# A DLRM tower on one core: samples of a quadrant side by side in zT, the tenth table gathered for one tile of four, the last layer 1 in two PSUM banks

## The chip, the core and the metric

The kernel runs on one core of a Trainium2 chip. A core has five engines with queues of their own: TensorE (PE, which multiplies; PEld is its loading of weights), VectorE (DVE), ScalarE (ACT), GpSimd (POOL) and SyncE (SP, which here only issues transfers). They wait for one another through semaphores. SBUF is the working memory and PSUM, in banks, is where PE writes. The metric is the device time of one execution, in microseconds (us); lower is better.

## The reference

Each of 512 samples has one dense vector of 128 numbers and one row of each of 26 tables. The inner products of all pairs of these 27 vectors (351 of them), with the dense vector behind them, go through three layers. All of it is in float32.

```python
e = jnp.stack([tbl_0[ids[:, 0]], ..., tbl_25[ids[:, 25]]], axis=1)     # 512 x 26 x 128
T = jnp.concatenate([r_dense[:, None, :], e], axis=1)                  # 512 x 27 x 128
Z = jnp.einsum('bnd,bmd->bnm', T, T)
z = Z[:, iu0, iu1]                                                     # the pairs above the diagonal
h = jnp.concatenate([z, r_dense], axis=1)                              # 512 x 479
h = jnp.maximum(h @ W_top1 + b_top1, 0.0)                              # 512
h = jnp.maximum(h @ W_top2 + b_top2, 0.0)                              # 256
y = h @ W_top3
```

Ten of the tables have 1000 rows ("small"), the other sixteen 1250 to 125000 ("large").

## The kernel before

The samples are cut into four tiles (NT) of 128. Everything meets in `vec`, which holds for each sample its 27 vectors turned by 90 degrees (the 128 numbers across the partitions), with the last three of the 27 repeated, in 32 places.

**How vectors come in.** The ten small tables are picked: DVE makes one-hot matrices of the ids (`one_hot`, L413), splits each table into three bf16 parts (`split`, L402 and L405), and PE multiplies part by one-hot for all 512 samples at once (`pick_rows`, L261, L266, L271: 3 x 8 passes a table); ACT copies the result from PSUM to `vec` (`keep_pick`). The tenth pick has a bank of its own, pG, and is made in two pieces, for tile 0 (128 columns) ahead of tile 0's pair products and for tiles 1 to 3 (384 columns) behind them. The large tables are gathered row by row with indirect transfers from POOL's queue (L227, 64 of them); PE transposes chunks of four tables (`turn`, L244) into one of two banks, pT[0] and pT[1], and ACT copies them to `vec` (`keep`). The dense vectors are loaded as rows, transposed by PE after pick 0 (L337), and copied by ACT to `dnT` and to two places of `vec`.

**What is done per tile.** `dots(t)` (L288) makes all pair products of a tile in 64 multiplications, 128 passes, into pZ, two samples of each half tile at a time. A quadrant is 32 partitions of pZ and holds 32 of the samples. `spread_even` on ACT and `spread_odd` on DVE (L422, L424, L427; copies under a mask) put the products of each quadrant into `zT`, where they lie as layer 1 wants them; the samples of a quadrant are every second column there. DVE takes a quadrant when ACT is through with it. Then `layer1_dense` (L300) and `layer1` (L310) sum into pH, `relu1` on ACT (L480) gives h1, `layer2` (L322 for the bias, L325) sums into pG, and `layer3` on DVE (L433) finishes the tile. pZ is also the place of picks 0 to 8, so `dots(0)` waits until those are copied, and `dots(t)` waits until DVE is through with tile t-1.

**What sets the order.** It is written out by hand, engine by engine. On PE: nine picks with turns of tiles 0 and 1 behind them (`behind`), the tenth pick around `dots(0)`, and then, tile by tile, products, layers, and turns of tiles 2 and 3 (`filling`) in the gaps. A turn waits until ACT has copied the chunk before the last from its bank.

The lines around the change on ACT, where the order within a tile is fixed:

```python
            for t in range(1, NT + 1):
                for u, c in filling(t - 1):
                    keep(u, c)
                if t < NT:
                    spread_even(t)
                relu1(t - 1)
```

Of the kernel before, what the change touches and what calls it, by code (L numbers as in the profile page):

```python
# [19 lines left out]
HR = 8  # L20
# [11 lines left out]
C1 = N1 // P  # L32
TC = 4
# [40 lines left out]
def build(nc, ids, ids_small, take, dense, small, tables, w1z, w1d, w2, b2, w3, out):  # L74
    chunks = [list(range(f, min(f + TC, NL))) for f in range(0, NL, TC)]
    NC = len(chunks)

    with ExitStack() as ctx:
# [9 lines left out]
        idx = sb("idx", [P, NT, NL], I32)  # L88
# [3 lines left out]
        dn = sb("dn", [P, NT, D])  # L92
        rows = sb("rows", [P, NT, NL, D])
# [11 lines left out]
        h2 = sb("h2", [P, N2])  # L105
# [5 lines left out]
        b2_s = sb("b2_s", [1, N2])  # L111
        ones = sb("ones", [1, P])

# [3 lines left out]
        pH = ps("pH", [P, C1, P])  # L117
        pG = ps("pG", [P, B])
# [20 lines left out]
        got = [[sem(f"got{t}_{c}") for c in range(NC)] for t in range(NT)]  # L139
# [24 lines left out]
        sum2 = sem("sum2")  # L164
        y_done = sem("y_done")

        def turn_of(t, c):

            return 1 + t * NC + c

        def behind(o):

            if o == 0:
                return []
            first = [(0, c) for c in range(NC) if min(c + 1, 4) == o]
            return first + [(1, c) for c in range(NC) if min(NH - 4 + (c + 1) // 2, NH - 2) == o]

        def filling(t):

            if t == 0:  # L180
                return [(2, 0)]
            if t == 1:
                return [(2, c) for c in range(1, NC)]
            if t == 2:
                return [(3, c) for c in range(NC)]
            return []
# [3 lines left out]
        @block.sync  # L190
        def _(sp):
            sp.dma_start(idx[:, :, :], ids).then_inc(ids_in, 16)
            sp.dma_start(raw[:, 0, 0:HEAD, :], small[0][:, 0:HEAD, :]).then_inc(head_in, 16)
            sp.dma_start(raw[:, 0, HEAD:HR, :], small[0][:, HEAD:HR, :]).then_inc(raw_in[0], 16)
            for o in range(1, NH):
                sp.dma_start(ids_all[:, o:o + 1, :],
                             ids_small[:, o:o + 1, :].broadcast_to([P, 1, B])).then_inc(ids_all_in[o], 16)
                if o >= RAW:

                    sp.wait_ge(picked, (o - RAW) * HR + 1)  # L200
                sp.dma_start(raw[:, o % RAW, :, :], small[o]).then_inc(raw_in[o % RAW], 16)
# [6 lines left out]
            sp.dma_start(b2_s[:, :], b2).then_inc(small_in, 16)  # L208
            sp.dma_start(w3_s[:, :], w3.broadcast_to([P, N2])).then_inc(small_in, 16)

            sp.wait_ge(y_done, NT)
            sp.dma_start(out, y[:, :]).then_inc(stored, 16)
            sp.wait_ge(stored, 16)

        @block.gpsimd
        def _(pool):
            pool.memset(ident[:, :], 1.0).then_inc(id_zero, 1)
            pool.wait_ge(id_zero, 1)
            pool.affine_select(out=ident[:, :], in_=ident[:, :], compare_op=ALU.is_equal, fill=0.0, base=0,
                               pattern=[[-1, P]], channel_multiplier=1).then_inc(id_done, 1)  # L220
            pool.iota(row_s[:, :], pattern=[[1, HR]], base=0, channel_multiplier=HR,
                      allow_small_or_imprecise_dtypes=True).then_inc(rows_done, 1)
            pool.wait_ge(ids_in, 16)
            for t in range(NT):
                for c in range(NC):
                    for f in chunks[c]:
                        pool.indirect_dma_start(  # L227
                            rows[:, t, f, :], None, tables[f],
                            bass.IndirectOffsetOnAxis(ap=idx[:, t, f:f + 1], axis=0)).then_inc(got[t][c], 16)

        @block.tensor
        def _(pe):
            def turn(t, c):
                n = turn_of(t, c)

                pe.wait_ge(got[t][c], 16 * len(chunks[c]))
                if n == 2:

                    pe.wait_ge(dense_kept, 1)
                elif n > 2:  # L240

                    pe.wait_ge(kept, n - 2)
                for k, f in enumerate(chunks[c]):
                    last = pe.transpose(pT[n % 2][:, k, :], rows[:, t, f, :], ident[:, :])  # L244
                last.then_inc(turned, 1)

            def pick_rows(o, a, b):

                if 4 <= o < NH - 1 and a == 0:

                    pe.wait_ge(pick_kept, o - 3)
# [22 lines left out]
            def dots(t):  # L274

                pe.wait_ge(kept, turn_of(t, NC - 1))
                if t == 0:

                    pe.wait_ge(pick_kept, NH)
                else:  # L280
                    if t == 1:
                        pe.wait_ge(pick_kept, NH + 1)

                    pe.wait_ge(spread, t * Q)
# [6 lines left out]

            def layer1_dense(t):
                if t == 0:
                    pe.wait_ge(w1_in, 32)
                    pe.wait_ge(dense_kept, 1)
                else:

                    pe.wait_ge(act1, t)
                for n in range(C1):
                    pe.matmul(pH[:, n, :], w1d_s[:, n * P:(n + 1) * P], dnT[:, t * P:(t + 1) * P],  # L300
                              start=(n == 0), stop=False, skip_group_check=True)

            def layer1(t):
# [4 lines left out]
                for n in range(C1):  # L308
                    for j in range(NJ):
                        last = pe.matmul(pH[:, n, :], w1z_s[:, j, n * P:(n + 1) * P], zT[:, t, j, :],  # L310
                                         start=False, stop=(j == NJ - 1), skip_group_check=True)
                last.then_inc(sum1, 1)

            def layer2(t):
                if t == 0:
                    pe.wait_ge(small_in, 48)

                    pe.wait_ge(pick_kept, NH + 1)
                else:

                    pe.wait_ge(y_done, t)
                pe.matmul(pG[:, 0:N2], ones[:, :], b2_s[:, :], start=True, stop=False)  # L322
                pe.wait_ge(act1, t + 1)
                for k in range(C1):
                    last = pe.matmul(pG[:, 0:N2], h1[:, k, :], w2_s[:, k, :], start=False, stop=(k == C1 - 1))  # L325
# [6 lines left out]
            for o in range(NH - 1):  # L332
                pick_rows(o, 0, B)
                if o == 0:
                    pe.wait_ge(dense_in, 16)
                    for t in range(NT):
                        last = pe.transpose(pT[0][:, t, :], dn[:, t, :], ident[:, :])  # L337
                    last.then_inc(turned, 1)
# [8 lines left out]
            dots(1)  # L347
            layer1(0)
            for t, c in filling(1):
                turn(t, c)  # L350
            layer2(0)
            dots(2)
            layer1_dense(1)
            layer1(1)
            for t, c in filling(2)[:3]:
                turn(t, c)
            layer2(1)
            for t, c in filling(2)[3:]:
                turn(t, c)
            dots(3)  # L360
            layer1_dense(2)
            layer1(2)
            layer2(2)
            layer1_dense(3)
            layer1(3)
            layer2(3)

        def product_part(t, q, g, odd):
# [3 lines left out]
            first = H * (q // 2) + q % 2  # L372
            to = zT[QP * g:QP * g + r, t, :, first:first + H - 1:2]
# [4 lines left out]
        def third_part(t, q):  # L378
            g = Q - 1
            c = NV * (q % 2) + NR + 1  # L380
            first = H * (q // 2) + q % 2
            to = zT[QP * g:QP * (g + 1), t, 0:NX, first:first + H - 1:2]
# [8 lines left out]
        def _(dve):  # L391
# [37 lines left out]
            def layer3(t):  # L429
# [3 lines left out]
                dve.scalar_tensor_tensor(h2[:, :], pG[:, 0:N2], 0.0, w3_s[:, :], ALU.max, ALU.mult,  # L433
# [17 lines left out]
        def _(act):  # L451
# [3 lines left out]
            def keep(t, c):  # L455
                n = turn_of(t, c)
                act.wait_ge(turned, n + 1)
                s, w = NH - 2 + c * TC, len(chunks[c])
# [8 lines left out]
            def spread_even(t):  # L467
                act.wait_ge(dotted, t + 1)
                for q in range(Q):
# [5 lines left out]
            def relu1(t):  # L475
# [4 lines left out]
                act.activation(h1[:, :, :], pH[:, :, :], ACT.Relu).then_inc(act1, 1)  # L480
# [3 lines left out]
            for o in range(NH - 1):  # L484
# [6 lines left out]
                if o == 0:  # L491
                    act.wait_ge(turned, 1)
                    of = pT[0][:, :, :].rearrange("p t b -> p (t b)")
                    copy(dnT[:, :], of)
                    to = copies(2)
                    copy(to, of.unsqueeze(2).broadcast_to(to.shape)).then_inc(dense_kept, 1)
                for t, c in behind(o):
                    keep(t, c)
            act.wait_ge(picked, NH * HR)
            keep_pick(NH - 1, 0, 1)  # L500
            act.wait_ge(ones_done, 1)
            spread_even(0)
            act.wait_ge(picked, (NH + 1) * HR)
# [69 lines left out]
```

## Time and profile before

| | us |
|---|---|
| runs shown: median (lowest to highest) of 3 | 122.0 (121.73 to 123.19) |
| the profiled execution: its time | 121.8 |
| its span, first to last instruction | 120.0 |
| PE busy | 107.6 |
| DVE busy | 81.1 |
| POOL busy | 61.5 |
| ACT busy | 42.4 |
| mean granted clock of TensorE, share of full | 0.986 |

Busy time of PE includes passes that wait in its pipeline, so a busy share is not a measure of what it could do. "Chain" below means the chain of work that ended last, followed back from the last instruction; its pieces have a start and a length, both in us from the start of the span. A float32 multiplication is two passes, so 64 multiplications show as x128.

### The profile page before, as it was taken

Reading aid. Unit: us, or ns where it says so; the run is one execution under the profiler, and the core shown is the slowest. Engines: PE = TensorE matmul, PEld = TensorE weight load, DVE = VectorE, ACT = ScalarE, POOL = GpSimd, SP = SyncE. Lnnn points to the kernel's source line nnn. Section 1 sums busy time; section 2 is a strip of 40 time slices with the busy share of each in tenths; the row PEclk is TensorE's granted clock in tenths of the full one; section 3 lists DMA queues with packets and bytes.
Section 4 is the critical chain, followed back from the end, with each engine's and each line's share of the span. In section 5 each row is a group of like instructions: output and inputs, shape, how many; then the busy total and the mean of one; then the engine's idle time right before and its main releaser. Section 6 shows DMA issues by size and latency. Waiting matters only on the chain.

```text
span 120.0 us, 2530 instructions
## 1 busy us (share of the span) xinstructions
PE 107.6 (90%) x1028; PEld 74.7 (62%) x1028; DVE 81.1 (68%) x190; ACT 42.4 (35%) x98; POOL 61.5 (51%) x71
## 2 busy tenths in 40 slices
PE   5999999999999999999899719994999798998792
PEld 5735454545454454545796519983899568977670
DVE  4599999999999999990006970089606980199401
ACT  4001955314050304151409800298009821491010
POOL 2577767777677776777767777677000000000000
PEclk9999999999999999999999995899999999999999
DMA  2899956647382889211222212121000000000000
GB/s 55 248 352 391 339 154 193 197 120 231 99 253 77 279 312 300 68 53 44 66 49 53 56 44 71 49 57 55 22 5 0 3 0 5 0 5 0 0 0 1
DMA packets 6622, 12.92 MB, mean 108 GB/s; under 512 B 1873, under 2 KB 3922, under 8 KB 6610
## 3 DMA queue, kind: packets, MB, share of 16 engines
q1 hardware_dynamic: 4418, 8.43, 21.1%
q0 software_dynamic: 2048, 4.20, 12.7%
q10 hardware_dynamic: 144, 0.13, 0.5%
q8 instruction: 8, 0.13, 0.4%
q14 instruction: 4, 0.03, 0.1%
HBM read 12.75 MB, written 0.00 MB: 106 GB/s over the span
## 4 chain that ended last, share of the span: by engine, by line
PE 72%; DVE 12%; ACT 11%; issue 2%; POOL 0%; DVEq 0%; ACTq 0%; POOLq 0%
PE pZ L288 14%; PE pZ L261 14%; PE pZ L266 13%; PE pZ L271 13%; ACT zT L453 8%; DVE zT L424 7%; PE pG L325 5%; PE pT L244 4%; PE pT L331 3%; PE pH L310 2%; DVE zT L422 2%; DVE zT L427 2%; ACT vec L453 2%; ACT h L480 1%; PE pG L322 1%
## 5 line engine op out<-in xcount | busy, mean ns | idle before, releaser
L227 POOL DMA_INDIRECT rows<-tbl,idx x64 | 60.7, 949 | 21.8 <-issue 19.2
L413 DVE TENSOR_SCALAR hot<-ids_all,row_s 128x512 bf16<-128x512 int16 x80 | 26.2, 397 | 1.6 <-DMA ids_all<-ids_small 1.6
L453 ACT ACTIVATE vec<-pZ 128x512 f32<-128x512 f32 (+1 forms) x9 | 11.5, 1276 | 38.4 <-PE pZ L271 38.4
L422 DVE COPY_PREDICATED zT<-take_s,pZ 32x96 f32<-32x96 int32 x16 | 5.9, 369 | 27.2 <-ACT zT L453 26.8
L453 ACT ACTIVATE zT<-pZ 30x96 f32<-30x96 f32 x64 | 15.9, 249 | 23.4 <-PE pZ L288 22.5
L288 PE MATMUL pZ<-vec 128*64 128x54 f32 x512 | 17.3, 234 | 4.7 <-DVE zT L427 3.5
L288 PEld LDWEIGHTS pZ<-vec 128*64 128x64 f32 x512 | 16.9, 149 | 5.7 <-issue 4.8
L261 PE MATMUL pZ<-hot,raw 128*128 128x512 bf16 x72 | 18.3, 401 | 0.0
L424 DVE COPY_PREDICATED zT<-take_s,pZ 30x96 f32<-30x96 int32 x48 | 17.6, 366 | 0.9
L266 PE MATMUL pZ<-hot,rest 128*128 128x512 bf16 x72 | 17.0, 379 | 0.0
L271 PE MATMUL pZ<-hot,low 128*128 128x512 bf16 x72 | 17.0, 379 | 0.0
L402 DVE TENSOR_TENSOR rest<-raw 128x1024 f32<-128x1024 f32 x10 | 12.7, 1268 | 0.0
L453 ACT ACTIVATE vec<-pT 128x512 f32<-128x512 f32 (+1 forms) x17 | 11.4, 689 | 3.2 <-PE pT L244 3.2
L405 DVE TENSOR_TENSOR low<-rest 128x1024 bf16<-128x1024 f32 x10 | 12.2, 1225 | 0.3
L271 PEld LDWEIGHTS pZ<-hot,low 128*128 128x128 bf16 x72 | 7.0, 98 | 8.5
L266 PEld LDWEIGHTS pZ<-hot,rest 128*128 128x128 bf16 x72 | 7.0, 98 | 8.6 <-DVE rest L402 0.3
L310 PE MATMUL pH<-zT,w1z_s 128*128 128x128 f32 x96 | 11.6, 277 | 0.8 <-DVE zT L427 0.8
L261 PEld LDWEIGHTS pZ<-hot,raw 128*128 128x128 bf16 x72 | 7.4, 103 | 7.7 <-DVE hot L413 0.7
L310 PEld LDWEIGHTS pH<-zT,w1z_s 128*128 128x128 f32 x96 | 11.0, 192 | 1.0 <-DVE zT L427 1.0
L244 PE MATMUL pT<-ident,rows 128*128 128x128 f32 x64 | 9.2, 273 | 2.6 <-ACT vec L453 2.6
L244 PEld LDWEIGHTS pT<-ident,rows 128*128 128x128 f32 x64 | 7.5, 140 | 4.5 <-issue 3.0
L325 PE MATMUL pG<-w_s,h 128*128 128x256 f32 x32 | 8.0, 392 | 0.6 <-ACT h L480 0.5
(31 smaller groups left out, 51.3 us busy)
## 6 DMA issues: line engine op xcount, KB each, us to landing
raw<-small SPq DMA_DIRECT2D x9, 512.0 KB, 3.4
ids_all<-ids_small SPq DMA_DIRECT2D x9, 128.0 KB, 4.8
rows<-tbl,idx POOLq DMA_INDIRECT x64, 2.6
w1z_s<-w1z SPq DMA_DIRECT2D x1, 768.0 KB, 6.5
w_s<-w SPq DMA_DIRECT2D x1, 512.0 KB
raw<-small SPq DMA_DIRECT2D x1, 384.0 KB, 3.8
dn<-dense SPq DMA_DIRECT2D x1, 256.0 KB, 5.9
w1d_s<-w1d SPq DMA_DIRECT2D x1, 256.0 KB, 4.3
```

The lines of the kernel that those rows point to most:

```text
L227: pool.indirect_dma_start(rows[:, t, f, :], None, tables[f], bass.IndirectOffsetOnAxis(ap=idx[:, t, f:f + 1], axis=0)).then_inc(got[t][c], 16)
L244: last = pe.transpose(pT[n % 2][:, k, :], rows[:, t, f, :], ident[:, :])
L261: pe.matmul(pick(o)[:, a:b], upper(raw[:, o % RAW, k, :]), hot[:, n % RING, a:b], start=(k == 0), stop=False)
L266: pe.matmul(pick(o)[:, a:b], upper(rest[:, o % 2, k, :]), hot[:, n % RING, a:b], start=False, stop=False)
L271: pe.matmul(pick(o)[:, a:b], low[:, o % 2, k, :], hot[:, n % RING, a:b], start=False, stop=(k == HR - 1)).then_inc(picked, 1)
L288: last = pe.matmul(pZ[H * c:H * (c + 1), p, 0:2 * NV].rearrange("m (h n) -> m h n", h=2), v.rearrange("d h n -> d (h n)"), v[:, :, 0:NV], ...
L310: last = pe.matmul(pH[:, n, :], w1z_s[:, j, n * P:(n + 1) * P], zT[:, t, j, :], start=False, stop=(j == NJ - 1), skip_group_check=True)
L325: last = pe.matmul(pG[:, 0:N2], h1[:, k, :], w2_s[:, k, :], start=False, stop=(k == C1 - 1))
L402: dve.tensor_tensor(rest[:, o % 2, :, :], raw[:, o % RAW, :, :], upper(raw[:, o % RAW, :, :]), ALU.subtract).then_inc(rest_done, 1)
L413: dve.tensor_scalar(hot[:, n % RING, :], ids_all[:, o, :], row_s[:, k:k + 1], None, ALU.is_equal).then_inc(hot_done, 1)
L424: dve.copy_predicated(*product_part(t, q, g, 1))
L453: return act.activation(to, of, ACT.Copy)
```

## The change

There are six edits.

1. The samples of a tile are put into `vec` in another order (`paired`, on the host, for the ids; for the dense vectors in ACT's copies), so that a quadrant's 32 samples are neighbouring columns of `zT`: `first:first + H - 1:2` becomes `q * NP:(q + 1) * NP`.
2. The dense vectors are transposed on the host and loaded straight into `dnT`; PE's transposes and ACT's copy to `dnT` go, and ACT fills the two places of `vec` with two copies.
3. The tenth small table is gathered for tile 0, as a seventeenth field, and picked for tiles 1 to 3 only. The chunk sizes of the tiles become a table.
4. For tiles 0 to 2 the bias of layer 2 is no longer a multiplication by ones on PE: DVE adds it (a new instruction in `layer3`), and layer 2 of the next tile waits for that instruction instead of the end of `layer3`.
5. PE's order within a tile: `layer1_dense(t)` moves ahead of `dots(t + 1)`, the turns move together, and ACT runs `relu1` ahead of the last quadrant of `spread_even`.
6. Layer 1 of tile 3 sums into pT[0] and pT[1] instead of pH, two of its four column blocks in each; its Relu is two instructions, and layer 2 starts on the first half.

```diff
+FIELDS = [list(range(t > 0, NL + 1)) for t in range(NT)]
+SIZES = [[4, 4, 4, 4, 1], [4, 4, 4, 4], [4, 4, 4, 4], [4, 4, 4, 3, 1]]
...
+        pL = [pT[i][:, 0:C1 // 2, :] for i in range(2)]
...
+            return {0: [(2, 0), (2, 1)], 1: [(2, 2), (2, 3), (3, 0)], 2: [(3, c) for c in range(1, len(CHUNKS[3]))]}[t]
...
-                    sp.dma_start(dn[:, :, :], dense.rearrange("(p t) d -> p t d", t=NT)).then_inc(dense_in, 16)
+                    sp.dma_start(dnT[:, :], dense).then_inc(dense_in, 16)
...
             def dots(t):
-                pe.wait_ge(kept, turn_of(t, NC - 1))
+                pe.wait_ge(kept, turned_of(t))
                 if t == 0:
-                    pe.wait_ge(pick_kept, NH)
+                    pe.wait_ge(dense_kept, 1)
+                    pe.wait_ge(pick_kept, NH - 1)
...
+            def sums(t, n):
+                if t == NT - 1:
+                    return pL[n // 2][:, n % 2, :], n % 2 == 0
+                return pH[:, n, :], n == 0
...
             def layer2(t):
...
-                    pe.wait_ge(y_done, t)
-                pe.matmul(pG[:, 0:N2], ones[:, :], b2_s[:, :], start=True, stop=False)
+                    pe.wait_ge(shifted, t)
+                last_tile = t == NT - 1
+                if last_tile:
+                    pe.matmul(pG[:, 0:N2], ones[:, :], b2_s[0:1, :], start=True, stop=False)
                 pe.wait_ge(act1, t + 1)
                 for k in range(C1):
+                    if last_tile and k == C1 // 2:
+                        pe.wait_ge(act1, t + 2)
...
-            pick_rows(NH - 1, 0, P)
             dots(0)
             pick_rows(NH - 1, P, B)
-            layer1_dense(0)
             for t, c in filling(0):
                 turn(t, c)
...
+            layer1_dense(0)
+            for t in range(1, NT):
+                dots(t)
+                layer1(t - 1)
+                if t < NT - 1:
+                    for u, c in filling(t):
+                        turn(u, c)
+                    layer2(t - 1)
+                    layer1_dense(t)
+            layer1_dense(NT - 1)
+            layer2(NT - 2)
+            layer1(NT - 1)
+            layer2(NT - 1)
...
             def layer3(t):
...
+                if t < NT - 1:
+                    dve.tensor_tensor(h2[:, 0, :], of, b2_s[:, :], ALU.add).then_inc(shifted, 1)
+                    dve.wait_ge(shifted, t + 1)
...
-            for t in range(1, NT + 1):
-                for u, c in filling(t - 1):
-                    keep(u, c)
-                if t < NT:
-                    spread_even(t)
-                relu1(t - 1)
+            for t, c in filling(0):
+                keep(t, c)
+            for t in range(1, NT):
+                spread_even(t, range(Q - 1))
+                relu1(t - 1)
+                spread_even(t, range(Q - 1, Q))
+                if t < NT - 1:
+                    for u, c in filling(t):
+                        keep(u, c)
+            relu1(NT - 1)
```

PE around the products of tile 0 and up to those of tile 2, before (in these rows hot is a one-hot, raw, rest and low are the three parts of a table, rows are gathered rows; x counts multiplications):

```order
L244 MATMUL pT0<-ident,rows 128x128 x4
L261 MATMUL pG<-hot,raw 128x128 x8
L266 MATMUL pG<-hot,rest 128x128 x8
L271 MATMUL pG<-hot,low 128x128 x8
L288 MATMUL pZ<-vec 64x54 x64
```

And now, in the same place:

```order
L241 MATMUL pT0<-ident,rows 128x128 x4
L286 MATMUL pZ<-vec 64x54 x64
L258 MATMUL pG<-hot,raw 128x384 x8
L263 MATMUL pG<-hot,rest 128x384 x8
L268 MATMUL pG<-hot,low 128x384 x8
L241 MATMUL pT1<-ident,rows 128x128 x4
L241 MATMUL pT0<-ident,rows 128x128 x4
L305 MATMUL pH<-dnT,w1d_s 128x128 x4
L286 MATMUL pZ<-vec 64x54 x64
```

The 24 multiplications with 128 columns are gone, and a second turn stands ahead of layer 1's dense part.

PE from the products of tile 1 to those of tile 2, before:

```order
L288 MATMUL pZ<-vec 64x54 x64
L310 MATMUL pH<-zT,w1z_s 128x128 x12
L244 MATMUL pT0<-ident,rows 128x128 x4
L244 MATMUL pT1<-ident,rows 128x128 x4
L244 MATMUL pT0<-ident,rows 128x128 x4
L322 MATMUL pG<-b2_s,ones 128x256
L325 MATMUL pG<-w2_s,h1 128x256 x4
L288 MATMUL pZ<-vec 64x54 x64
```

And now:

```order
L286 MATMUL pZ<-vec 64x54 x64
L315 MATMUL pH<-zT,w1z_s 128x128 x12
L241 MATMUL pT1<-ident,rows 128x128 x4
L241 MATMUL pT0<-ident,rows 128x128 x4
L241 MATMUL pT1<-ident,rows 128x128 x4
L336 MATMUL pG<-w2_s,h1 128x256 x4
L305 MATMUL pH<-dnT,w1d_s 128x128 x4
L286 MATMUL pZ<-vec 64x54 x64
```

The bias multiplication has gone from ahead of layer 2, and layer 1's dense part has come in behind it.

PE from the products of tile 3 to the end, now (before, the dense part, layer 1 and layer 2 of tile 2 and then those of tile 3 followed one another, each with its bias):

```order
L286 MATMUL pZ<-vec 64x54 x64
L315 MATMUL pH<-zT,w1z_s 128x128 x12
L305 MATMUL pT0<-dnT,w1d_s 128x128 x2
L305 MATMUL pT1<-dnT,w1d_s 128x128 x2
L336 MATMUL pG<-w2_s,h1 128x256 x4
L315 MATMUL pT0<-zT,w1z_s 128x128 x6
L315 MATMUL pT1<-zT,w1z_s 128x128 x6
L330 MATMUL pG<-b2_s,ones 128x256
L336 MATMUL pG<-w2_s,h1 128x256 x4
```

Layer 1's dense part of tile 3 now stands ahead of layer 2 of tile 2, and the last layer 1 fills pT0 first and pT1 after it.

## Rows read from the trace of the kernel before

**Rows 1.** The page's slices: busy tenths in 40 slices of 3 us, and the granted clock.
```profile
PE   5999999999999999999899719994999798998792
...
DVE  4599999999999999990006970089606980199401
...
PEclk9999999999999999999999995899999999999999
```

**Rows 2.** The chain in order of time: start, length, what (engine, tile, line).
```profile
11.66 0.44 PE pT L337 x4
...
57.03 0.45 PE pG L261 x8
...
58.94 3.96 PE pZ L288 x128
...
71.68 5.50 PE pZ L288 x128
```

**Rows 3.** Timeline from 78 us: start, length, engine, line, operation, count, idle before.
```profile
85.40 0.30 DVE L427 COPY_PREDICATED zT<-take_s,pZ 32x64 f32<-32x64 int32 x1
...
103.45 1.16 PE L300 MATMUL pH<-dnT,w1d_s 128*128 128x128 f32 x8
...
104.45 2.84 PE L310 MATMUL pH<-zT,w1z_s 128*128 128x128 f32 x24
```

**Rows 4.** The chain between the products of tiles 1 and 2.
```profile
82.02 0.50 ACT vec L453
...
83.28 0.62 PE pG L322 x2
83.90 1.93 PE pG L325 x8
```

**Rows 5.** Groups by line and form: busy us, mean ns of one, idle before.
```profile
L227 POOL DMA_INDIRECT rows<-tbl,idx x64 | 60.7, 949 | 21.8 <-issue 19.2 <-DMA idx<-ids 2.6
...
L402 DVE TENSOR_TENSOR rest<-raw 128x1024 f32<-128x1024 f32 x10 | 12.7, 1268 | 0.0
L453 ACT ACTIVATE zT<-pZ 30x96 f32<-30x96 f32 x48 | 12.0, 249 | 23.2 <-PE pZ L288 22.5
...
L422 DVE COPY_PREDICATED zT<-take_s,pZ 32x96 f32<-32x96 int32 x16 | 5.9, 369 | 27.2 <-ACT zT L453 26.8
...
L427 DVE COPY_PREDICATED zT<-take_s,pZ 32x64 f32<-32x64 int32 x16 | 4.8, 298 | 0.2
...
L453 ACT ACTIVATE vec<-pT 128x1024 f32<-128x1024 f32 x1 | 1.9, 1947 | 0.0
...
L453 ACT ACTIVATE vec<-pG 128x384 f32<-128x384 f32 x1 | 0.9, 854 | 0.0
...
L453 ACT ACTIVATE vec<-pG 128x128 f32<-128x128 f32 x1 | 0.4, 384 | 0.3 <-PE pG L271 0.3
```

**Rows 6.** Timeline around three waits of PE: for ACT, for DVE, for ACT.
```profile
56.63 1.06 ACT L453 ACTIVATE vec<-pZ 128x512 f32<-128x512 f32 x1 [4.06 <-PE pZ L271]
...
58.41 0.38 ACT L453 ACTIVATE vec<-pG 128x128 f32<-128x128 f32 x1 [0.29 <-PE pG L271]
...
71.68 5.49 PE L288 MATMUL pZ<-vec 128*64 128x54 f32 x128 [3.47 <-DVE zT L427]
...
82.65 0.63 PE L244 MATMUL pT<-ident,rows 128*128 128x128 f32 x4 [1.74 <-ACT vec L453]
```

**Rows 7.** The chain from the products of tile 3 to the end.
```profile
99.58 3.97 PE pZ L288 x128
...
112.11 2.96 PE pH L310 x24
...
115.74 2.01 PE pG L325 x8
```

**Rows 8.** Windows: length, busy of five engines, granted clock, DMA share, GB/s.
```profile
72.20:72.60 0.40, 0.40 (x20) 0.40 (x17) 0.00 (x0) 0.00 (x0) 0.40 (x1) 0.87 0.44 113
...
75.60:76.00 0.40, 0.40 (x14) 0.40 (x13) 0.00 (x0) 0.00 (x0) 0.40 (x1) 0.61 0.26 72
```

More of the change, by code:

```diff
@@ L32 @@
 C1 = N1 // P
+FIELDS = [list(range(t > 0, NL + 1)) for t in range(NT)]
+SIZES = [[4, 4, 4, 4, 1], [4, 4, 4, 4], [4, 4, 4, 4], [4, 4, 4, 3, 1]]
+CHUNKS = [[FIELDS[t][sum(SIZES[t][:c]):sum(SIZES[t][:c + 1])] for c in range(len(SIZES[t]))] for t in range(NT)]
 TC = 4
@@ L91, in build @@
         ident = sb("ident", [P, P])
-        dn = sb("dn", [P, NT, D])
-        rows = sb("rows", [P, NT, NL, D])
+        rows = sb("rows", [P, NT, NL + 1, D])
         raw = sb("raw", [P, RAW, HR, D])
@@ L138, in build @@
         small_in = sem("small_in")
-        got = [[sem(f"got{t}_{c}") for c in range(NC)] for t in range(NT)]
+        got = [[sem(f"got{t}_{c}") for c in range(len(CHUNKS[t]))] for t in range(NT)]
         stored = sem("stored")
@@ L164, in build, with turned_of @@
         sum2 = sem("sum2")
+        shifted = sem("shifted")
         y_done = sem("y_done")
         def turn_of(t, c):
-            return 1 + t * NC + c
+            return sum(len(CHUNKS[u]) for u in range(t)) + c
+        def turned_of(t):
+            return turn_of(t, len(CHUNKS[t]))
         def behind(o):
[L173 to L176, printed above, removed]
+            first = [(0, c) for c in range(len(CHUNKS[0])) if min(c + 1, 4) == o]
+            return first + [(1, c) for c in range(len(CHUNKS[1])) if min(NH - 4 + (c + 1) // 2, NH - 2) == o]
         def filling(t):
[L180 to L186, printed above, removed]
+            return {0: [(2, 0), (2, 1)], 1: [(2, 2), (2, 3), (3, 0)], 2: [(3, c) for c in range(1, len(CHUNKS[3]))]}[t]
         block = ctx.enter_context(nc.Block())
@@ L224, in _ @@
             for t in range(NT):
-                for c in range(NC):
-                    for f in chunks[c]:
+                for c, fields in enumerate(CHUNKS[t]):
+                    for f in fields:
                         pool.indirect_dma_start(
@@ L234, in turn @@
                 n = turn_of(t, c)
[L236 to L243, printed above, removed]
+                pe.wait_ge(got[t][c], 16 * len(CHUNKS[t][c]))
+                if n >= 2:
+                    pe.wait_ge(kept, n - 1)
+                for k, f in enumerate(CHUNKS[t][c]):
                     last = pe.transpose(pT[n % 2][:, k, :], rows[:, t, f, :], ident[:, :])
@@ L247, in pick_rows @@
             def pick_rows(o, a, b):
-                if 4 <= o < NH - 1 and a == 0:
+                if 4 <= o < NH - 1:
                     pe.wait_ge(pick_kept, o - 3)
@@ L294, in layer1_dense @@
                     pe.wait_ge(w1_in, 32)
-                    pe.wait_ge(dense_kept, 1)
-                else:
+                    pe.wait_ge(dense_in, 16)
+                elif t < NT - 1:
                     pe.wait_ge(act1, t)
                 for n in range(C1):
-                    pe.matmul(pH[:, n, :], w1d_s[:, n * P:(n + 1) * P], dnT[:, t * P:(t + 1) * P],
-                              start=(n == 0), stop=False, skip_group_check=True)
+                    to, first = sums(t, n)
+                    pe.matmul(to, w1d_s[:, n * P:(n + 1) * P], dnT[:, t * P:(t + 1) * P],
+                              start=first, stop=False, skip_group_check=True)
             def layer1(t):
@@ L309, in layer1 @@
                     for j in range(NJ):
-                        last = pe.matmul(pH[:, n, :], w1z_s[:, j, n * P:(n + 1) * P], zT[:, t, j, :],
+                        last = pe.matmul(sums(t, n)[0], w1z_s[:, j, n * P:(n + 1) * P], zT[:, t, j, :],
                                          start=False, stop=(j == NJ - 1), skip_group_check=True)
-                last.then_inc(sum1, 1)
+                    if n == C1 - 1 or (t == NT - 1 and n == C1 // 2 - 1):
+                        last.then_inc(sum1, 1)
             def layer2(t):
@@ L316, in layer2 @@
                     pe.wait_ge(small_in, 48)
-                    pe.wait_ge(pick_kept, NH + 1)
+                    pe.wait_ge(pick_kept, NH)
                 else:
-                    pe.wait_ge(y_done, t)
-                pe.matmul(pG[:, 0:N2], ones[:, :], b2_s[:, :], start=True, stop=False)
+                    pe.wait_ge(shifted, t)
+                last_tile = t == NT - 1
+                if last_tile:
+                    pe.matmul(pG[:, 0:N2], ones[:, :], b2_s[0:1, :], start=True, stop=False)
                 pe.wait_ge(act1, t + 1)
                 for k in range(C1):
-                    last = pe.matmul(pG[:, 0:N2], h1[:, k, :], w2_s[:, k, :], start=False, stop=(k == C1 - 1))
+                    if last_tile and k == C1 // 2:
+                        pe.wait_ge(act1, t + 2)
+                    last = pe.matmul(pG[:, 0:N2], h1[:, k, :], w2_s[:, k, :],
+                                     start=(k == 0 and not last_tile), stop=(k == C1 - 1))
                 last.then_inc(sum2, 1)
@@ L371, in product_part @@
             c = NV * (q % 2) + 2 * g + odd
[L372 to L373 removed]
+            to = zT[QP * g:QP * g + r, t, :, q * NP:(q + 1) * NP]
             of = pZ[QP * q:QP * q + r, :, c:c + 2 * Q * (NJ - 1) + 1:2 * Q]
@@ L380, in third_part @@
             c = NV * (q % 2) + NR + 1
-            first = H * (q // 2) + q % 2
-            to = zT[QP * g:QP * (g + 1), t, 0:NX, first:first + H - 1:2]
+            to = zT[QP * g:QP * (g + 1), t, 0:NX, q * NP:(q + 1) * NP]
             of = pZ[QP * q:QP * (q + 1), :, c:c + NX]
@@ L457, in keep @@
                 act.wait_ge(turned, n + 1)
-                s, w = NH - 2 + c * TC, len(chunks[c])
+                s, w = NH - 3 + CHUNKS[t][c][0], len(CHUNKS[t][c])
                 copy(vec[:, t, :, s:s + w],
@@ L465, in keep_pick, with spread_even @@
                 copy(vec[:, a:b, :, o - 2], of.rearrange("p (t b) -> p t b", t=b - a)).then_inc(pick_kept, 1)
-            def spread_even(t):
+            def spread_even(t, quadrants):
                 act.wait_ge(dotted, t + 1)
-                for q in range(Q):
+                for q in quadrants:
                     for g in range(Q):
@@ L479, in relu1 @@
                     act.wait_ge(sum2, t)
-                act.activation(h1[:, :, :], pH[:, :, :], ACT.Relu).then_inc(act1, 1)
+                if t < NT - 1:
+                    act.activation(h1[:, :, :], pH[:, :, :], ACT.Relu).then_inc(act1, 1)
+                    return
+                for i in range(2):
+                    act.wait_ge(sum1, t + 1 + i)
+                    act.activation(h1[:, i * C1 // 2:(i + 1) * C1 // 2, :], pL[i], ACT.Relu).then_inc(act1, 1)
             act.dma_start(ids_all[:, 0:1, :],
@@ L491, in _ @@
                 if o == 0:
[L492 to L496, printed above, removed]
+                    act.wait_ge(dense_in, 16)
+                    of = dnT[:, :].rearrange("d (c h p) -> d c p h", h=2, p=NP)
+                    for s in range(NR + 2, QP, 3):
+                        last = copy(vec[:, :, :, s].rearrange("d t (c p h) -> d (t c) p h", p=NP, h=2), of)
+                    last.then_inc(dense_kept, 1)
                 for t, c in behind(o):
                     keep(t, c)
+            act.wait_ge(ones_done, 1)
+            spread_even(0, range(Q))
             act.wait_ge(picked, NH * HR)
[L500 to L503, printed above, removed]
             keep_pick(NH - 1, 1, NT)
-            for t in range(1, NT + 1):
-                for u, c in filling(t - 1):
-                    keep(u, c)
-                if t < NT:
-                    spread_even(t)
-                relu1(t - 1)
+            for t, c in filling(0):
+                keep(t, c)
+            for t in range(1, NT):
+                spread_even(t, range(Q - 1))
+                relu1(t - 1)
+                spread_even(t, range(Q - 1, Q))
+                if t < NT - 1:
+                    for u, c in filling(t):
+                        keep(u, c)
+            relu1(NT - 1)
 def kernel(**inputs):
@@ L523 @@
     assert filled <= P * HR
+    paired = np.arange(P).reshape(P // H, 2, NP).transpose(0, 2, 1).reshape(P)
     x = {k: np.ascontiguousarray(v) for k, v in inputs.items()}
@@ L555 @@
         "take": take,
-        "dense": x["r_dense"],
+        "dense": np.ascontiguousarray(x["r_dense"].reshape(P, NT, D).transpose(2, 1, 0)).reshape(D, B),
         "w1z": w1z,
@@ L562 @@
     }
-    for f in large:
+    for f in gathered:
         arrays[f"tbl_{f}"] = x[f"tbl_{f}"]
```

48 lines of the change are left out of this document (12 added, 36 removed).

## The prediction

> **What bounds the kernel now.** I read the page's slices first: PE is busy nearly throughout, DVE until slice 23 and in blocks after it, and PEclk is low in two slices only, 24 and 25 [rows 1]. So there are two stages, and the chain of waits, read next, names the bound of each. Up to 57.0 us it is PE alone: nine rounds of 24 passes, transposes between them. After that the chain is a relay for each of four sample tiles: the pair products on PE (128 passes, 3.96 us at full clock), the first quadrant's four copies on ACT, then twenty masked copies on DVE; the next tile's products may start only when DVE is done, since they overwrite pZ. In tiles 1 and 2 PE and ACT are level with DVE, so I also read the timeline there.
>
> Call D0 to D3 the ends of the pair products of tiles 0 to 3. Before, D1 = 71.68 + 5.50 = 77.18 [rows 2], and DVE ends that tile at 85.40 + 0.30 = 85.70 [rows 3], D1 + 8.52; tile 2's products could start 0.14 later, at D1 + 8.66. PE itself is done with what stands ahead of them at 83.90 + 1.93 = 85.83 [rows 4]: both are level there.
>
> **Sum, part by part.**
>
> *Pick phase.* The four dense transposes of L337 go, 0.44 us on PE [rows 2]; one transpose for the tenth table comes, a quarter of a group of four, 0.11. Pick 8 then ends 0.33 earlier. ACT writes the dense vectors after pick 0 with two copies of 512 single elements, where one of 512 and one of 1024 stood (the latter 1.95 us [rows 5]). By the two pG copies a single element costs (854 - 384) / 256 = 1.84 ns over 149 fixed [rows 5], so 1.1 us each: less than before, and covered by pick 1 on PE. Without that cover it would cost 2.2 once. The 65th gather shifts every later one by 0.95 + 0.30 = 1.25 us (60.7 and 19.2 over 64 gathers [rows 5]); they end near 60.7 + 21.8 + 1.25 = 84 us, and the last are turned at D2 + 5.5, about 94 us below, so it costs nothing; without that slack it would be 1.25 on tile 3.
>
> *Tile 0's pick of the tenth table.* PE's 24 passes from 57.03 (three groups of 0.45) and ACT's copy behind them go [rows 2, 6]. What is late next is ACT's copy of pick 8: it started right behind pick 8, at 56.63, and took 1.06 [rows 6]. Now: 56.63 - 0.33 + 1.06 + 0.15 (the delay from copy to PE, 58.41 + 0.38 to 58.94) = 57.51 instead of 58.94 for the start of tile 0's products. Gain 1.43. The relay of tile 0 is unchanged, so tile 1's products start at 71.68 - 1.43 = 70.25.
>
> *Quadrants lie together.* Writes to zT go from a step of 8 bytes to runs of 128. Bounds: the 20 masked copies cost 298 ns for 64 elements and 369 for 96 [rows 5], 2.22 ns an element with 156 fixed; DVE's plain subtraction has (1268 - 156) / 1024 = 1.09. If the step causes the whole difference, 96 elements would take 261 and 64 take 226, which is 16 x 0.107 + 4 x 0.072, about 2.0 us a tile. If not, nothing. I take nothing, because ACT writes the same step: 249 ns for 96 elements [rows 5], 1.04 an element over the same 149 fixed, against 1.84 where each element stands alone 128 bytes on. A step of 8 bytes costs ACT next to nothing (at most 16 ns a copy).
> The Trainium skill, "SBUF — State Buffer", Specifications (TRN2), speaks against this edit too: a line of SBUF is 16 bytes and two hits in it are enough for full bandwidth; a step of 8 bytes has two. By that rule the edit is worth 0 and the sum stays; by a reading in which every step other than one costs, it would be the 2.0 us a tile above. The ACT rows agree with the rule; no row shows DVE.
>
> *Tile 1.* ACT does the same sum of work before its first transposed chunk, 16 copies and a Relu, only with the Relu ahead of the last quadrant. So that chunk is kept at 82.02 + 0.50, and PE's waiting turn starts at 82.65 [rows 4, 6], as before (D1 + 5.47). Behind it stood the turn 0.63, the bias passes 0.62, layer 2 1.93, then the next products. Now the bias passes are gone and layer 1's dense part stands there instead: from 103.45 to 104.45 with some overlap [rows 3], I take 0.95. Tile 2's products start at D1 + 5.47 + 0.63 + 1.93 + 0.95 = D1 + 8.98. That is 0.32 behind DVE's D1 + 8.66: PE takes over the wait.
>
> *Tile 2.* The same sum with four chunks of which the last is single, about 0.07 more: D2 + 9.05. The old order had a further turn and an ACT copy between layer 2 and the products.
>
> *DVE's added sum* of bias (one pass over 256 elements, about 0.43 by the rate above) sits behind the tile's masked copies, where DVE waits for the next products; only layer 2 of the next tile waits for it, 8 us later. Cost nothing.
>
> *Tail.* D3 was 99.58 + 3.97 = 103.55; layer 1 of tile 3 starts 112.11 - 103.55 = 8.56 after it and lasts 2.96 [rows 7]. Behind it stood the Relu and layer 2, together 2.68 (115.07 to 117.75). Two banks let the first half's Relu run under layer 1, and the second's (0.4) under the first passes of layer 2. But the bias passes of this tile stay, and they were hidden under the Relu. Now 0.62 + 2.0, about 2.6: a gain of 0.1 only.
>
> With the low clock in tile 1 as before: 70.25 + 5.50 = 75.75; + 8.98 = 84.73; + 3.96 + 9.05 = 97.74; + 3.96 + 8.56 = 110.26; + 2.96 + 2.6 = 115.8, against 117.75. Gain 1.9. The profiled execution took 121.8 (span 120.0), the median of the runs is 122.0. So **119.9 us**.
>
> **The clock.** The products of tile 1 took 5.50 instead of 3.96, because the granted clock was at 1.2 GHz from about 72.5 to 75.9 (0.87 in one row, 0.61 in the other, 0.5 between [rows 8]). Ahead of it PE had idled 3.47 us; after an idle of 1.74 it stayed at 2.4 [rows 6]. The price is 1.54 for 3.4 us at the low level, 0.45 a us. The change leaves PE two such stretches: before tile 1, where PE now ends 0.44 later relative to D0 (four more transposes) and idles about 3.0; and a new one before the last layer 1, where dense part and layer 2 now end at about D3 + 5.9 (layer 1 2.84 [rows 3], dense 0.95, Relu and layer 2 2.1) and PE idles some 2.65 instead of 0.8. Both lie between 1.74 and 3.47, so each may or may not fall.
>
> **Rivals.**
> 1. One of the two stretches costs clock (the forecast; in the tail it is worth about as much): 119.9. For it: one like it fell before. Chance 0.42.
> 2. Neither: 119.9 - 1.54 = 118.4. For it: both are shorter than the one that fell. 0.18.
> 3. Both: 119.9 + 1.54 = 121.4. For it: both are longer than the one that did not fall, and the new one is long. 0.25. The Trainium skill, "TensorE: Matmul & The Clock Gate", Part 1, has the low clock as the default, which an idle PE falls back to; by that alone this rival would win, and the row at 1.74 shows that not every idle does it.
> 4. Runs of 128 bytes bring the masked copies to the rate of the plain subtraction: 2.0 us less in tiles 0 and 3; nothing in tiles 1 and 2, where PE is last. Both idle stretches shrink to about 1 us, so no low clock: 118.4 - 4.0 = 114.4. For it: masked copies cost twice a plain one. Against: ACT's rows. 0.10.
> 5. The other side: after the new idle of 2.65 the low level holds to the end. The tail's PE work is 5.5 us at full clock; at half, up to 5.5 more, so 118.4 + 5.5 = 123.9, or 125.4 if tile 1 fell too. It decides once the tail is low for longer than 1.9 / 0.45, about 4 us, on top of a low tile 1. Against: the level came back within 3.4 us of steady work. 0.05.
>
> **Numbers.** The likeliest is 119.9. The range 117.6 to 121.8 holds rivals 1 to 3 with half a us of error in the terms and leaves out 4 and 5. A measurement of this kernel can tell about 2%, here 2.4 us, from no change. Faster by more: rivals 2 and 4, and 0.13 of the forecast's 0.42, since 119.4 is within its error: 0.41. Slower by more: most of rival 5, 0.03. Within: 0.56.
>
> **What would show it.** Tile 0's products at 57.5. No row of 24 passes with 128 columns ahead of them. Masked copies still at 369 and 298 ns; if they are near 261 and 226, rival 4 holds. Tile 2's products waiting for nothing but PE, 8.98 after D1; if DVE releases them at 8.66, the PE sum is too long. The bias row in the chain between the last layer 1 and layer 2. PEclk below 1.0 behind the idle before tile 1, behind that of the last layer 1, or both. Wrong it would be above all if a step of 8 bytes does cost DVE time, or if the clock behaves differently at 2.65 and 3.0 us.

## The result and the profile after

| | before | after |
|---|---|---|
| median (lowest to highest), us | 122.33 (121.73 to 123.19), 4 runs | 113.88 (113.82 to 115.72), 4 runs |
| ratio, 95% interval | | 0.930 (0.923 to 0.938) |
| profiled execution: time, span | 121.8, 120.0 | 113.86, 112.1 |
| mean granted clock in it | 0.986 | 1.0 |
| DVE busy | 81.1 | 74.1 |

The change is faster by 7%. Executions of one kernel differ in how often the granted clock fell: medians are over all executions, ratios leave out the slow ones, and beside both stands the chain of one execution. The prediction said 119.9 and a range down to 117.6; the time lies below it, beside rival 4 (114.4), to which it gave 0.10.

The page's slices after the change (2.8 us each), against [rows 1]:

```profile
PE   4979999999999999999979996993999679999791
DVE  5499999999999999999200692089303953069401
PEclk9999999999999999999999999999999999999999
```

The picks fill PE up to slice 19, and behind them DVE's blocks are shorter. PEclk has no low slice. The groups by line and form name what became shorter, against [rows 5]:

```profile
L420 DVE COPY_PREDICATED zT<-take_s,pZ 30x96 f32<-30x96 int32 x48 | 12.5, 260 | 0.9
...
L455 ACT ACTIVATE zT<-pZ 30x96 f32<-30x96 f32 x48 | 11.6, 242 | 21.2 <-PE pZ L286 20.5
...
L418 DVE COPY_PREDICATED zT<-take_s,pZ 32x96 f32<-32x96 int32 x16 | 4.2, 263 | 23.8 <-ACT zT L455 23.4
...
L423 DVE COPY_PREDICATED zT<-take_s,pZ 32x64 f32<-32x64 int32 x16 | 3.6, 227 | 0.2
```

The masked copies take 263 and 227 ns instead of 369 and 298: the bound that the prediction had worked out (261 and 226) and not taken. ACT's copies lost 7 ns of the 16 possible. The chain in order of time, against [rows 2, 4, 7]:

```profile
16.79 0.44 PE pT L241 x4
...
57.42 3.96 PE pZ L286 x128
...
68.16 3.96 PE pZ L286 x128
...
77.61 0.77 PE pT L241 x4
78.38 1.73 PE pG L336 x8
80.11 0.89 PE pH L305 x8
81.00 3.90 PE pZ L286 x128
...
93.86 3.90 PE pZ L286 x128
...
104.32 2.94 PE pT L315 x24
107.26 0.62 PE pG L330 x2
107.89 1.94 PE pG L336 x8
```

The timeline shows what PE waited for ahead of three of these, against [rows 6]:

```profile
68.16 3.94 PE L286 MATMUL pZ<-vec 128*64 128x54 f32 x128 [1.02 <-DVE zT L423]
...
77.61 0.77 PE L241 MATMUL pT<-ident,rows 128*128 128x128 f32 x4 [1.76 <-ACT vec L455]
...
104.32 2.94 PE L315 MATMUL pT<-zT,w1z_s 128*128 128x128 f32 x24 [0.76 <-DVE zT L423]
```

Tile 0 starts its products at 57.42. From there to tile 1's it is 10.74 us instead of 12.74, and the idle ahead of them is 1.02 instead of 3.47. D1 is 72.12, tile 2 follows at D1 + 8.88, tile 3 at D2 + 8.96, the last layer 1 at D3 + 6.56 instead of 8.56.

### The profile page after: what moved, and what is told of

It is laid out like the page before. It is cut to its first block, busy times and chain, and to the rows that moved or that the text cites. A ratio compares the mean times of both kernels' runs of the same rounds, so it can differ in the third digit from the quotient of the medians.

```text
span 112.1 us, 2472 instructions
## 1 busy us (share of the span) xinstructions
PE 101.4 (90%) x995; PEld 70.3 (63%) x995; DVE 74.1 (66%) x193; ACT 42.2 (38%) x100; POOL 63.2 (56%) x72
## 3 DMA queue, kind: packets, MB, share of 16 engines
q1 hardware_dynamic: 4560, 8.56, 23.4%
## 4 chain that ended last, share of the span: by engine, by line
PE 68%; DVE 13%; ACT 12%; DMA 3%; issue 2%; DVEq 0%; ACTq 0%
PE pZ L263 14%; PE pZ L286 14%; PE pZ L268 14%; PE pZ L258 12%; ACT zT L455 8%; DVE zT L420 6%; PE pG L336 5%; PE pT L241 4%; DMA ids_all<-ids_small 3%; PE pT L315 3%; DVE hot L409 2%; ACT vec L455 2%; DVE zT L418 2%; DVE zT L423 2%; PE pH L305 2%
## 5 line engine op out<-in xcount | busy, mean ns | idle before, releaser
L227 POOL DMA_INDIRECT rows<-tbl,idx x65 | 62.4, 959 | 22.3 <-issue 19.5
L418 DVE COPY_PREDICATED zT<-take_s,pZ 32x96 f32<-32x96 int32 x16 | 4.2, 263 | 23.8 <-ACT zT L455 23.4
L286 PE MATMUL pZ<-vec 128*64 128x54 f32 x512 | 15.8, 223 | 1.8 <-DVE zT L423 1.0
L258 PE MATMUL pZ<-hot,raw 128*128 128x512 bf16 x72 | 17.3, 379 | 0.0
L286 PEld LDWEIGHTS pZ<-vec 128*64 128x64 f32 x512 | 15.3, 138 | 2.4 <-ACT vec L455 1.2
L420 DVE COPY_PREDICATED zT<-take_s,pZ 30x96 f32<-30x96 int32 x48 | 12.5, 260 | 0.9
L455 ACT ACTIVATE vec<-pT 128x512 f32<-128x512 f32 (+2 forms) x18 | 10.3, 610 | 0.7 <-PE pT L241 0.7
L315 PE MATMUL pH<-zT,w1z_s 128*128 128x128 f32 x72 | 8.8, 279 | 0.0
L315 PEld LDWEIGHTS pH<-zT,w1z_s 128*128 128x128 f32 x72 | 8.3, 192 | 0.2
```

Source lines behind the costliest of these rows:

```text
L227: pool.indirect_dma_start(rows[:, t, f, :], None, tables[f], bass.IndirectOffsetOnAxis(ap=idx[:, t, f:f + 1], axis=0)).then_inc(got[t][c], 16)
L258: pe.matmul(pick(o)[:, a:b], upper(raw[:, o % RAW, k, :]), hot[:, n % RING, a:b], start=(k == 0), stop=False)
L286: last = pe.matmul(pZ[H * c:H * (c + 1), p, 0:2 * NV].rearrange("m (h n) -> m h n", h=2), v.rearrange("d h n -> d (h n)"), v[:, :, 0:NV], ...
L315: last = pe.matmul(sums(t, n)[0], w1z_s[:, j, n * P:(n + 1) * P], zT[:, t, j, :], start=False, stop=(j == NJ - 1), skip_group_check=True)
L420: dve.copy_predicated(*product_part(t, q, g, 1))
L455: return act.activation(to, of, ACT.Copy)
```

## The experiments

Theory 1: the step of 8 bytes in zT made DVE's masked copies slow, and DVE is last in tiles 0 and 3. Theory 2: the gain comes from the other edits by a path that the sum missed.

**The step of 8 bytes again, the other five edits kept.**

```diff
-            to = zT[QP * g:QP * g + r, t, :, q * NP:(q + 1) * NP]
+            first = H * (q // 2) + q % 2
+            to = zT[QP * g:QP * g + r, t, :, first:first + H - 1:2]
...
-    paired = np.arange(P).reshape(P // H, 2, NP).transpose(0, 2, 1).reshape(P)
+    paired = np.arange(P)
```

> The changed kernel with one edit undone: a quadrant's samples are again every second column of zT (a step of 8 bytes). Theory 1 (the step doubles the rate cost of DVE's masked copies): they are back at 369 and 298 ns, tiles 0 and 3 get 2.0 us longer each, PE idles about 3.0 us ahead of tile 1's products and 2.65 us ahead of the last layer 1, and the time is 118.4 us if the clock holds, 119.9 if one idle stretch costs it, 121.4 if both do. Theory 2 (the gain comes from the other edits, by a path that the prediction's sum missed): it stays below 116.

Measured: 121.67 us against 121.71 of before, ratio 0.997 (0.990 to 1.004). Groups, then the waits ahead of tile 1's products (this view ends at 72 us) and of the last layer 1, then a window in that layer (columns as in [rows 8]):

```profile
L422 DVE COPY_PREDICATED zT<-take_s,pZ 30x96 f32<-30x96 int32 x48 | 17.5, 365 | 0.9
...
L420 DVE COPY_PREDICATED zT<-take_s,pZ 32x96 f32<-32x96 int32 x16 | 5.9, 370 | 23.3 <-ACT zT L457 22.9
L425 DVE COPY_PREDICATED zT<-take_s,pZ 32x64 f32<-32x64 int32 x16 | 4.8, 297 | 0.2
```

```profile
70.18 2.04 PE L286 MATMUL pZ<-vec 128*64 128x54 f32 x63 [3.02 <-DVE zT L425]
...
108.59 4.25 PE L315 MATMUL pT<-zT,w1z_s 128*128 128x128 f32 x24 [2.66 <-DVE zT L425]
```

```profile
110.00:111.00 1.00, 1.00 (x7) 1.00 (x7) 0.00 (x0) 0.38 (x1) 0.00 (x0) 0.50 0.00 0
```

Theory 2 falls: with the other five edits alone the whole gain is gone from the median. The masked copies are back at 370 and 297 ns, and the profiled execution took 119.73, the forecast's case to 0.2 us: PE idled 3.02 ahead of tile 1's products, which ran at full clock (3.96 in the chain), and 2.66 ahead of the last layer 1; the clock fell to 0.50 there, and that layer took 4.25 instead of 2.94. Against the change this execution is 5.9 longer: 2.0 in tile 0 (12.73 from products to products instead of 10.74), 2.0 ahead of the last layer 1 (D3 + 8.54 instead of 6.56), 1.6 for the fall (1.3 in layer 1, 0.3 in the bias passes) and 0.3 in tiles 1 and 2.

The median is 1.9 above that execution because the mean granted clock was 0.986 in only three of the ten executions (119.7 to 120.6); in three it was 0.971 or 0.972 and in four 0.944 or 0.958, up to 123.9. So the clock was low more often, or for longer, than the forecast allowed; where, in the other nine executions, no trace shows. At the same mean clock of 0.985 or 0.986 the five edits do gain: 120.12 in the median of three executions, against 121.71 of seven of before. That is 1.6 us, near the sum's 1.9, and the further falls take it back.

**That edit alone, on the kernel before.** The same lines the other way round, on the kernel before, and the dense vectors copied in the same order.

> The kernel before with that edit alone: a quadrant's samples lie together in zT, all else as it was. Theory 1: masked copies at 261 and 226 ns; tile 1's products start 2.0 us earlier, PE idles 1.5 us ahead of them and the clock holds (1.5 us more); tiles 1 and 2 gain nothing since PE and ACT are last there; ahead of the last layer 1 PE is last, so only about 0.8 us come back there: about 117.5 us. Theory 2: no change, 121.8.

Measured: 118.48 us, ratio 0.980 (0.972 to 0.988). The profiled execution, at full clock throughout, took 117.26; in the other four the mean clock was 0.985 and the time 118.3 to 118.7. The chain of the first:

```profile
59.46 3.96 PE pZ L288 x128
...
70.21 3.96 PE pZ L288 x128
...
82.68 3.90 PE pZ L288 x128
...
96.23 3.97 PE pZ L288 x128
...
107.85 2.69 PE pH L310 x24
```

From tile 0's to tile 1's products it is 10.75 us, 2.0 less than [rows 2]. Tile 2 follows at 74.17 + 8.51 and tile 3 at 86.58 + 9.65: little less than before (8.67 and 9.77, from [rows 7] and the line below), since PE and ACT are last there. The last layer 1 comes at D3 + 7.65, 0.9 less than before.

```profile
85.85 3.96 PE pZ L288 x128
```

So theory 1 holds in each place and in size in this execution, but that the clock would hold came true in one execution of five. At the mean clock that most executions of both kernels had (0.985 or 0.986) the edit alone gives 3.2 us: 118.55 against 121.71. The interval of the ratio reaches from 0.972 to 0.988, so the time alone shows little more than that the edit helps; the chain shows where.

**What the step costs by itself.** A kernel that holds only 96-element instructions on 32 partitions; the destination's step is 1, 2, 4 or 16 elements.

```diff
+STEPS = {"one": 1, "two": 2, "four": 4, "wide": 16}
...
+                    dve.copy_predicated(rows(pred[name], s, r), wide, products())
...
+                    dve.tensor_copy(rows(dcopy[name], s, r), products())
...
+                    dve.tensor_tensor(rows(dsum[name], s, r), products(),
+                                      plain[0:32, 0:96].rearrange("p (j b) -> p j b", j=3), ALU.add)
...
+                    act.activation(rows(acopy[name], s, r), products(), ACT.Copy)
```

> No part of the tower: only 96-element instructions on 32 partitions, the destination's step being 1, 2, 4 or 16 float32 elements (4, 8, 16, 64 bytes); the output is zeros. Masked copies on DVE from PSUM with the products' pattern and a broadcast mask, the same from three contiguous runs, the same with a full mask; plain copy and sum on DVE with the products' pattern; copy on ACT. Theory 1a (any step other than 1 costs DVE a second beat, whatever the operation): all DVE groups about 260 at step 1 and 365 at 2. Theory 1b (only the masked write is sensitive): masked copies 260 and 365, plain copy and sum 260 at steps 1 and 2. Theory 1c (it is the destination's step together with PSUM's strided read): the copies from contiguous runs stay at 260. ACT: 242 at step 1, 249 at 2, about 320 at 16.

Its groups, two instructions each (pred is the masked copy as in the kernel, flat the one from contiguous runs, full the one with a full mask; dcopy and dsum are DVE's plain copy and sum, acopy is ACT's copy):

```profile
L79 DVE COPY_PREDICATED pred_four<-mask,pZ 32x96 f32<-32x96 int32 x2 | 1.0, 663 | 0.0
L79 DVE COPY_PREDICATED pred_wide<-mask,pZ 32x96 f32<-32x96 int32 x2 | 1.0, 662 | 0.0
...
L87 DVE COPY dcopy_four<-pZ 32x96 f32<-32x96 f32 x2 | 0.7, 414 | 0.0
...
L84 DVE COPY_PREDICATED full_two<-masks,pZ 32x96 f32<-32x96 int32 x2 | 0.6, 395 | 0.0
L81 DVE COPY_PREDICATED flat_two<-mask,pZ 32x96 f32<-32x96 int32 x2 | 0.6, 395 | 0.0
L79 DVE COPY_PREDICATED pred_two<-mask,pZ 32x96 f32<-32x96 int32 x2 | 0.6, 370 | 0.0
...
L99 ACT ACTIVATE acopy_four<-pZ 32x96 f32<-32x96 f32 x2 | 0.5, 342 | 0.0
...
L87 DVE COPY dcopy_two<-pZ 32x96 f32<-32x96 f32 x2 | 0.4, 244 | 0.0
L79 DVE COPY_PREDICATED pred_one<-mask,pZ 32x96 f32<-32x96 int32 x2 | 0.4, 248 | 0.0
L81 DVE COPY_PREDICATED flat_one<-mask,pZ 32x96 f32<-32x96 int32 x2 | 0.4, 245 | 0.0
...
L87 DVE COPY dcopy_one<-pZ 32x96 f32<-32x96 f32 x2 | 0.4, 237 | 0.0
L89 DVE TENSOR_TENSOR dsum_one<-pZ,plain 32x96 f32<-32x96 f32 x2 | 0.4, 235 | 0.0
L89 DVE TENSOR_TENSOR dsum_two<-pZ,plain 32x96 f32<-32x96 f32 x2 | 0.4, 228 | 0.0
...
L99 ACT ACTIVATE acopy_one<-pZ 32x96 f32<-32x96 f32 x2 | 0.4, 232 | 0.0
L99 ACT ACTIVATE acopy_two<-pZ 32x96 f32<-32x96 f32 x2 | 0.4, 235 | 0.0
```

At a step of two theory 1b holds, and 1a and 1c fall. There the plain copy and the sum on DVE and the copy on ACT pay nothing (237 to 244, 235 to 228, 232 to 235), while the masked copy goes from 248 to 370, and the forms with the other source or the other mask from 245 and 244 to 395. At a step of four everything pays: masked 663, plain 414, ACT 342. A step of 16 is no worse for DVE (662 and 401), a little for ACT (363). The plain rows lie 16 to 32 ns below the 260 expected. Why a masked write is sensitive earlier stays open.

**The tenth table picked for tile 0 again.**

```diff
-FIELDS = [list(range(t > 0, NL + 1)) for t in range(NT)]
+FIELDS = [list(range(1, NL + 1)) for t in range(NT)]
...
+            pick_rows(NH - 1, 0, P)
             dots(0)
```

> The changed kernel with the tenth table picked for tile 0 again (24 passes of 128 columns and one ACT copy ahead of tile 0's pair products, no seventeenth gather). By the prediction's sum tile 0's products start 1.4 to 1.5 us later, at 58.8 to 58.9, and the whole is 1.5 longer: 115.3. If the wait only moves (the next stage absorbs it): 113.9.

Measured: 114.89 us, 1.0 above the change. In the profiled execution, which lost clock later and took 116.45, tile 0's products start at 58.40, 0.98 later than in the change, with the first turn at 16.74 (there 16.79). The gather is worth 1.0 and nothing absorbs it. The expected 1.4 to 1.5 was too much: it was the whole gain up to tile 0, 1.43 in the sum, of which 0.44 belongs to the dense transposes, which stay away here.

**What bounds the changed kernel: the turn that waits.** In tiles 1 and 2 that turn goes behind layer 2 and the next dense part, and chunk (3, 1) moves to tile 1.

```diff
...
-                    for u, c in filling(t):
+                    ahead = 2
+                    for u, c in filling(t)[:ahead]:
                         turn(u, c)
                     layer2(t - 1)
                     layer1_dense(t)
+                    for u, c in filling(t)[ahead:]:
+                        turn(u, c)
```

> The changed kernel with PE's order in tiles 1 and 2 altered: two turns, then layer 2 and the next dense part, and only then the turns that wait for ACT (four chunks in tile 1, three in tile 2). Theory 1 (in these tiles the turn that waits 1.76 us for ACT holds back layer 2 and the dense part behind it, and so the next products): tile 2's products start about 7.45 us after D1 instead of 8.88, tile 3's about 7.2 after D2 instead of 8.96, together 3.2 less: 110.7 us. Theory 2 (DVE's masked copies or ACT's copies end last there anyway): no more than 0.5 less, 113.4.

Measured: 111.87 us, ratio to the kernel before 0.915 (0.906 to 0.924). Its chain:

```profile
17.59 0.44 PE pT L241 x4
...
68.98 3.94 PE pZ L286 x128
...
80.49 3.90 PE pZ L286 x128
...
91.65 3.97 PE pZ L286 x128
```

Tile 2 follows at D1 + 7.57 and tile 3 at D2 + 7.26: 1.3 and 1.7 less, 3.0 together, 3.2 expected. The time fell by 2.0 only: the first turn comes at 17.59, not 16.79, and tile 0's products 0.8 later with it. No edit here touches that stretch; both chains begin with the load of the first ids, which took 3.42 us in the change and 4.00 here. In the profiled executions of the next three versions it took 3.79 to 4.10, so their times carry a late start too. Behind DVE's gain PE's order was thus the bound of tiles 1 and 2, as the prediction had it.

**The bias passes ahead of the last layer 1.** Layer 2 of tile 3 sums into pH.

```diff
...
             layer2(NT - 2)
+            pe.matmul(last, ones[:, :], b2_s[0:1, :], start=True, stop=False)
             layer1(NT - 1)
...
```

> The changed kernel with layer 2 of tile 3 summed into pH, free by then, and its bias passes issued ahead of the last layer 1, where PE waits for DVE. Theory 1 (the bias passes, 0.62 us, stand between the last layer 1 and layer 2 and eat what the two banks save): 0.5 to 0.6 less, 113.3. Theory 2 (the second half's Relu would be last there without them): 113.8.

The end of its chain, a wait in tile 2 in its timeline, and a window behind that wait (length, busy of five engines, granted clock, DMA share, GB/s):

```profile
106.33 2.94 PE pT L315 x24
109.28 1.74 PE pH L337 x8
```

```profile
90.72 0.79 PE L241 MATMUL pT<-ident,rows 128*128 128x128 f32 x4 [1.75 <-ACT vec L458]
```

```profile
92.00:93.00 1.00, 1.00 (x3) 0.77 (x3) 0.00 (x0) 0.05 (x1) 0.00 (x0) 0.50 0.00 0
```

From the end of layer 1 to that of layer 2 it is 1.75 us (109.27 to 111.02) instead of 2.57: 0.8 less, more than expected: 0.62 for the bias passes, and layer 2 itself is 0.2 shorter behind layer 1 (1.74 instead of 1.94), for a reason that stays open. The median is 115.28 all the same: in three of its four executions the mean clock was 0.985, in the profiled one by a fall behind the idle of 1.75; the fourth, at full clock, took 113.36. As a time this run is inconclusive; the term is shown by the chain.

**Both.**

> Both: later turns and early bias. By theory 1 of each the savings add up: 110.1 us. If either is covered by the other's stage: 110.7 or 113.3.

Measured: 110.74 us (110.31 to 110.88), ratio to the kernel before 0.902 (0.894 to 0.910), at full clock in all four executions. The savings add up, but for the late start again (tile 0's products at 58.19, in the change at 57.42). Against the version with later turns alone, at full clock too, the profiled executions differ by 0.84 (111.72 and 110.88): so the early bias shows in the time as well. This version beats both kernels.

**One bank for the last layer 1.**

```diff
-                if t == NT - 1:
-                    return pL[n // 2][:, n % 2, :], n % 2 == 0
                 return pH[:, n, :], n == 0
...
```

> The changed kernel with the last layer 1 in the one bank pH again, one Relu behind it and layer 2 after that; the dense part of tile 3 waits for the Relu of tile 2. By the prediction's sum the two banks are worth 0.1 us only, because the bias passes are covered by the Relu with one bank and are not with two: 114.0. If the overlap of Relu and layer 1 counts in full: 0.6 longer, 114.5.

Measured: 115.5 us, with a clock of 0.985 in two of four executions. The two at full clock took 114.75 and 115.06, 0.9 and 1.2 above the change, but tile 0's products start 0.7 later in the one trace (58.12), so the time decides nothing. The end of its chain:

```profile
106.79 2.88 PE pH L313 x24
109.70 0.61 ACT h L477
110.35 2.01 PE pG L331 x8
```

From layer 1's end, 109.67, to layer 2's, 112.36, it is 2.69 us against 2.57 with two banks, and from D3 on 12.19 against 12.07. The two banks are worth 0.1, as the sum had it.

## Why the prediction was wrong, by its steps

- *Pick phase and tenth table:* right. Tile 0's products at 57.42, forecast 57.51. That it agrees to 0.1 is partly luck, as the start of the picks alone moved by up to 0.8 between executions.
- *Quadrants lie together:* the term that failed. "I take nothing, because ACT writes the same step." Measured, it is 0.106 and 0.071 us a copy, 2.0 us in tile 0 and 2.0 in tile 3. ACT's row was no witness for a masked copy on DVE: the probe shows that plain writes on either engine don't feel a step of two and masked ones do. The row that did speak, 2.22 ns an element against 1.09, was seen, and its cause left open at 0.10; the bound worked out from it was met within 2 ns.
- The Trainium skill, "SBUF — State Buffer", Specifications (TRN2), asks for two hits in a line of 16 bytes. The plain copies and the sum agree with it (237 and 244 ns, 235 and 228 ns at steps 1 and 2). The masked copy differs (248 and 370), and there the measurement decides.
- *Tiles 1 and 2:* right. D1 + 8.88 and D2 + 8.96, forecast 8.98 and 9.05, with PE last behind its wait for ACT. With the step back it was 9.03 and 9.08.
- *Tail:* right. 2.57 us, forecast 2.6, with the bias row in the chain.
- *The clock:* the forecast of one fall hung on the failed term. With DVE faster the two idles are 1.02 and 0.76, and in the profiled execution no clock is lost (1.54 in the sum); in one of the four, at 115.72, the mean was 0.985. But the bracket itself was too simple: it weighed an idle by its length alone, with 1.74 us as safe and 3.47 as one that falls. With the step back the clock held after 3.02 and fell after 2.66; after 1.77 in tile 2 it held in the change and fell with the tenth table picked and with one bank, and with the bias early it fell after 1.75.

So 119.9 less 2.0 twice for the masked copies, 1.54 for the clock and 0.45 of small terms (0.1 each at tile 0's start and in tiles 1 and 2, the rest in the products and the tail) gives 113.9, as measured. Edits 2, 4 and 5 were not undone one by one; what they are worth is read from the chain alone.

## What to carry to other kernels

When an operation costs twice per element what its neighbours cost, measure what the factor comes from before pricing an edit that touches it; another engine's row, or another operation's, doesn't stand for it. Masked copies of float32 were cheapest here with their destination in runs: a step of two already cost half as much again. An engine's gain is worth what it is last for: in the medians the edit alone gave 3.2 us, the other five none (1.6 where the mean clock was the same), all six 8.4; ahead of the last layer 1 PE was last at D3 + 7.65 with the edit alone, where the changed order lets it begin at D3 + 6.56.

## What the runs showed of the hardware

- A masked copy of 96 float32 elements on 32 partitions takes 248, 370, 663 and 662 ns at destination steps of 1, 2, 4 and 16 elements; a plain DVE copy 237, 244, 414 and 401.
- The clock: of 13 executions of the kernel before, three ran at full clock (median 120.18 us), seven at a mean of 0.985 or 0.986 (121.71) and three at 0.972 (122.69). Which idle of PE is followed by a fall wasn't decided by its length alone: 1.75 us was, 1.77 was twice and once wasn't, and 3.02 wasn't.
